# Small inputs in one array, decay masks first on ScalarE, part of the weight and modulation work on GpSimd

## What was changed

Seven things are changed together:

- The slopes, the condition vector and the q, k biases come as one host-made array `cols` in one transfer, ahead of everything else; six small transfers go. The third part of wqkv is loaded right behind the second, and the modulation weights go round three buffers instead of two.
- The decay factors and the masks' exponentials come first on ScalarE. The masks' arguments are no longer made by GpSimd: ScalarE takes `exp(scale * difc)` with one slope per instruction, 16 of 128x128 instead of 4 of 128x512.
- The hi parts of the k and v weights (`wqkv_hi(1)`, `wqkv_hi(2)`) are made by GpSimd.
- `mod_sum(3)` and `mod_sum(4)` (LN2's shift and scale) are made by GpSimd, in seven operations each, one ahead of slot 0 and one at the end of slot 0, in GpSimd's list ahead of the next tile's `ln1_rstd`.
- The state's decay `sdec` is one operation with a broadcast operand instead of four, and comes first on VectorE.
- TensorE does v tiles 0 and 1 right behind the eight q, k tiles, with the transposes of tiles 2 and 3 behind them.
- In slot 0 VectorE takes `guard`, then `att_lo(0)` and the q, k splits, with the scaling of the output weights between them; ScalarE makes the output weights' hi parts between the q, k tiles.

The core of the diff:

```diff
@@ -75,7 +75,7 @@
         wo_in = h2_f32[:, 6144:8192].rearrange("p (k n) -> p k n", k=KT)
-        wm_in = [h2_f32[:, 8192 + j * 2048:8192 + (j + 1) * 2048].rearrange("p (k n) -> p k n", k=KT) for j in range(2)]
+        wm_in = [h2_f32[:, 8192 + j * 2048:8192 + (j + 1) * 2048].rearrange("p (k n) -> p k n", k=KT) for j in range(3)]
         h2_last = (NT - 1) * H_TILE
@@ -99,7 +99,7 @@
         scl = [stage[:, i * 1024 + D:(i + 1) * 1024] for i in range(2)]
-        colsum = [stage[:, j * D:(j + 1) * D] for j in range(2)]
+        colsum = [stage[:, j * D:(j + 1) * D] for j in (0, 1, 0, 2, 3, 1)]
         idxi = stage[:, 1024:1024 + P].bitcast(I32)
@@ -271,12 +274,12 @@
         def _(sp):
-            sp.dma_start(cT, cond).then_inc(in_cond, 16)
+            sp.dma_start(cols_in, cols).then_inc(in_cols, 16)
             wm = wmod.rearrange("(k p) (s n) -> p k s n", p=P, s=6)
...
             def load_wmod(j):
-                wait(sp, colsum_done, j - 1)
-                sp.dma_start(wm_in[j % 2], wm[:, :, MODS.index(PIECES[j]), :]).then_inc(in_wmod[j % 2], 16)
+                wait(sp, colsum_done, j - 2)
+                sp.dma_start(wm_in[j % 3], wm[:, :, MODS.index(PIECES[j]), :]).then_inc(in_wmod[j % 3], 16)
@@ -293,24 +296,17 @@
             load_wq(1)
+            load_wq(2)
             load_x(1)
-            for r in range(R):
-                sp.dma_start(spart[HD * r:HD * r + HD, :],
-                             slopes_rg[r:r + 1, :].to_broadcast([HD, KT])).then_inc(in_small, 16)
-            row = slopes.rearrange("(a n) -> a n", a=1)
-            sp.dma_start(slp, row.to_broadcast([P, H])).then_inc(in_small, 16)
-            sp.dma_start(bqk, bqk_cols).then_inc(in_small, 16)
-            load_wq(2)
             load_wmod(2)
+            load_wmod(3)
             brow = bqkv.rearrange("(a n) -> a n", a=1)
...
             load_x(2)
-            load_wmod(3)
+            load_wmod(4)
             sp.dma_start(wo_in, wout.rearrange("(k p) n -> p k n", p=P)).then_inc(in_wout, 16)
-            load_x(3)
-            load_wmod(4)
-            for v in range(4, NU):
+            for v in range(3, NU):
                 load_x(v)
@@ -415,16 +412,28 @@
-            def mask_args(r):
-                out_ = mask_r[:, r, :].rearrange("p (g i) -> p g i", g=KT)
-                head = nsl.rearrange("p (g r) -> p g r", r=R)[:, :, r]
-                TT(out_, difc.unsqueeze(1).to_broadcast([P, KT, C]), head.unsqueeze(2).to_broadcast([P, KT, C]),
-                   ALU.mult).then_inc(mask_arg, 1)
+            def wqkv_hi(j):
+                pool.wait_ge(in_wq[j], 16)
+                for k in range(KT):
+                    TT(wqkv_hl[:, j, 0, k, :], wq_in[j][:, k, :], w_scale.to_broadcast([P, D]), ALU.mult).then_inc(wq_hi[1], 1)
+            def mod_sum(j):
+                pool.wait_ge(in_wmod[j % 3], 16 * (j // 3 + 1))
+                w = [wm_in[j % 3][:, k, :] for k in range(KT)]
+                for k in range(KT):
+                    ins = TT(w[k], w[k], sil[:, k:k + 1].to_broadcast([P, D]), ALU.mult)
+                    if k % 2 == 1:
+                        chained(ins)
+                        ins = TT(w[k - 1], w[k - 1], w[k], ALU.add)
+                chained(ins)
+                TT(colsum[j], w[0], w[2], ALU.add).then_inc(pool_sum_done, 1)
...
                 pool.wait_ge(exp_done, 6 + r + 1)
+                pool.wait_ge(const_done, 1)
                 m3 = mask_r[:, r, :].rearrange("p (g i) -> p g i", g=KT)
@@ -458,6 +467,8 @@
                     state(n)
+                if n == 0:
+                    mod_sum(4)
                 if n > 0:
@@ -467,13 +478,16 @@
             ln1_rstd(0, 2)
-            pool.wait_ge(const_done, 1)
-            for r in range(R):
-                mask_args(r)
+            wqkv_hi(1)
+            wqkv_hi(2)
+            mask_cut(0)
+            mask_cut(1)
             ln1_rstd(2, 2)
-            for r in range(R):
-                mask_cut(r)
+            mask_cut(2)
+            mask_cut(3)
             ln1_rstd(4)
+            pool.wait_ge(silu_done, 1)
+            mod_sum(3)
             pool.wait_ge(sdec_done, 1)
@@ -558,12 +572,14 @@
                     nc.scalar.activation(wqkv_hl[:, j, 0, k, :], wq_in[j][:, k, :], ACT.Copy,
-                                         scale=W_SCALE).then_inc(wq_hi, 1)
+                                         scale=W_SCALE).then_inc(wq_hi[0], 1)
...
-                act.wait_ge(mask_arg, r + 1)
-                nc.scalar.activation(mask_r[:, r, :], mask_r[:, r, :], ACT.Exp).then_inc(exp_done, 1)
+                for g in range(KT):
+                    ins = nc.scalar.activation(mask_r[:, r, g * C:(g + 1) * C], difc, ACT.Exp,
+                                               scale=nsl[:, g * R + r:g * R + r + 1])
+                ins.then_inc(exp_done, 1)
@@ -600,6 +616,10 @@
+            act.wait_ge(const_done, 1)
+            decay_exp()
+            for r in range(R):
+                mask_exp(r)
             wqkv_hi(0)
@@ -609,34 +629,15 @@
                 nc.scalar.copy(h1_hl[:, 0, k, 0:UT], h).then_inc(hhi_first, 1)
-            wqkv_hi(1)
-            act.wait_ge(in_small, 16 * 6)
-            act.wait_ge(const_done, 1)
             for i in range(8):
                 qk_out(0, i)
-                if i == 0:
-                    wqkv_hi(2)
-                elif i == 1:
-                    decay_exp()
-                elif i == 2:
-                    modulate1(2)
-                    mask_exp(0)
-                elif i == 3:
-                    mask_exp(1)
-                elif i == 4:
-                    mask_exp(2)
-                elif i == 5:
-                    modulate1(3)
-                    mask_exp(3)
+            modulate1(2)
             mod_rows(0)
+            modulate1(3)
...
                 pre, odd = divmod(n - PRE_SLOT, 2)
-                if n == 0:
-                    for k in range(KT):
-                        act.wait_ge(wo_f, k + 1)
-                        nc.scalar.copy(wo_hl[:, 0, k, :], wo_in[:, k, :]).then_inc(wo_hi, 1)
                 if 4 <= n + 3 < NCH:
@@ -658,6 +659,9 @@
                         qk_out(n // 2 + 1, i)
+                        if n == 0 and i < KT:
+                            act.wait_ge(wo_f, i + 1)
+                            nc.scalar.copy(wo_hl[:, 0, i, :], wo_in[:, i, :]).then_inc(wo_hi, 1)
                 if n == 4:
@@ -745,7 +749,9 @@
-            dve.wait_ge(in_cond, 16)
+            dve.wait_ge(in_cols, 16)
+            V.tensor_scalar(nsp, spart, -1.0, None, ALU.mult)
+            V.tensor_scalar(nsl, slp, -1.0, None, ALU.mult).then_inc(const_done, 1)
             dve.wait_ge(silu_exp, 1)
@@ -753,10 +759,10 @@
-                dve.wait_ge(in_wmod[j % 2], 16 * (j // 2 + 1))
-                wait(dve, col_mm, (0, 0, 1, 2, 2, 3)[j])
-                wait(dve, mod_mm, (0, 0, 0, 0, 1, 1)[j])
-                w, t = wm_in[j % 2], colsum[j % 2]
+                dve.wait_ge(in_wmod[j % 3], 16 * (j // 3 + 1))
+                if j > 1:
+                    dve.wait_ge(col_mm, (1, 2)[j // 5])
+                w, t = wm_in[j % 3], colsum[j]
                 link0(V.tensor_scalar(t, w[:, 0, :], sil[:, 0:1], None, ALU.mult))
@@ -891,49 +897,44 @@
+            dve.wait_ge(exp_done, 1)
+            V.tensor_tensor(sdec[:, :].rearrange("p (g d) -> p g d", g=KT), ones[:, :].rearrange("p (g d) -> p g d", g=KT),
+                            bdec.unsqueeze(2).to_broadcast([P, KT, HD]), ALU.mult).then_inc(sdec_done, 1)
             stats1(0, 2)
...
             mod_sum(1)
-            wq_split(0, range(2))
+            wq_split(0)
             columns(0)
-            wq_split(0, range(2, KT))
-            dve.wait_ge(in_small, 16 * 6)
-            V.tensor_scalar(nsp, spart, -1.0, None, ALU.mult)
-            V.tensor_scalar(nsl, slp, -1.0, None, ALU.mult).then_inc(const_done, 1)
             for k in range(KT):
...
                                 ALU.subtract).then_inc(hlo_first, 1)
-            stats1(2, 2)
             wq_split(1)
...
             split_qk(0, 0)
+            split_qk(0, 1)
+            wq_split(2, range(1))
+            split_qk(0, 2)
+            wq_split(2, range(1, 2))
+            split_qk(0, 3)
+            wq_split(2, range(2, KT))
+            stats1(2, 2)
+            split_qk(0, 4)
+            split_qk(0, 5)
+            split_qk(0, 6)
+            mod_sum(2)
+            split_qk(0, 7)
             normalise1(2)
             normalise1(3)
-            split_qk(0, 1)
-            wq_split(2, range(2))
-            split_qk(0, 2)
-            wq_split(2, range(2, KT))
-            split_qk(0, 3)
+            dve.wait_ge(in_rows, 32)
+            v_out(0)
             lo1(2)
-            for g in range(KT):
-                ins = V.tensor_scalar(sdec[:, g * HD:(g + 1) * HD], ones[:, 0:HD], bdec[:, g:g + 1], None, ALU.mult)
-            ins.then_inc(sdec_done, 1)
-            split_qk(0, 4)
-            mod_sum(2)
-            split_qk(0, 5)
```

(96 more changed lines are left out.)

## The program it belongs to

```python
mod = (silu(c) @ wmod).reshape(1, 6, 1, 512)      # c: (1, 512), wmod: (512, 3072)
sa, ca, ga, sb, cb, gb = (mod[:, j] for j in range(6))
ga, gb = sign(ga) * max(|ga|, 0.25), sign(gb) * max(|gb|, 0.25)
h = layernorm(x) * (1 + ca) + sa
q, k, v = split(h @ Wqkv + bqkv)                  # 16 heads of 32
# block decays, from slopes s[h] and position i in a block:
#   scores[i, j] *= exp(-s * (i - j)) for i >= j, else 0
#   q_decay = exp(-s * i), k_decay = exp(-s * (block - i)), state *= exp(-s * block)
x = x + ga * (lightning_attn(q, k, v) @ Wout + bout)
h = layernorm(x) * (1 + cb) + sb
Wg, Wu, Wd = dequant_nvfp4(...)                   # gate, up: (4096, 512), down: (512, 4096)
x = x + gb * ((gelu_tanh(h @ Wg.T) * (h @ Wu.T)) @ Wd.T)
```

## Baseline

| | |
|---|---|
| time, median of 3 | 1231.51 us (1227.66 to 1232.6) |
| profiled execution | 1231.51 us, its span 1229.7 us |
| TensorE (PE) busy | 1186.7 us, 97% of the span |
| VectorE (DVE) busy | 929.8 us, 76% |
| ScalarE (ACT) busy | 589.9 us, 48% |
| GpSimd (POOL) busy | 343.9 us, 28% |
| mean granted TensorE clock | 0.994 |
| PE busy in 0 to 10, 10 to 20, ... 50 to 60 us | 0.00, 5.72, 7.25, 8.20, 8.96, 8.43 us |
| PE busy in 60 to 75 us, 75 to 100 us | 10.03, 24.52 us |
| granted clock in 20 to 30, 30 to 40, 40 to 50 us | 0.92, 0.91, 0.83 |

### One profiled run, no edit

One profiled execution on the slowest core, in us unless ns is written; L12 is line 12 of the kernel. 1 busy time (PEld: TensorE's weight loads), 2 busy tenths in 40 slices (PEclk: granted clock), 3 DMA queues, 4 the chain that ended last, 5 costly groups with the idle time before them and its releaser, 6 DMA issues.

```text
span 1229.7 us, 26696 instructions
## 1 busy us (share of the span) xinstructions
PE 1186.7 (97%) x10638; PEld 864.6 (70%) x10638; DVE 929.8 (76%) x1400; ACT 589.9 (48%) x1083; POOL 343.9 (28%) x399
## 2 busy tenths in 40 slices
PE   4889999999899999999999999999999999999998
PEld 3557666666777777777777777777777777777775
DVE  7878788877688768857885786688668857885555
ACT  5535456553555445444554554355445444544433
POOL 2322244443343114302520441044124303420000
PEclk9999999999999999999999999999999999999999
DMA  9310111113111001100110111011001100100001
GB/s 328 135 35 3 36 49 49 49 50 138 31 38 36 18 18 35 34 18 22 47 36 2 35 34 35 18 35 34 19 18 34 34 18 29 41 0 1 35 34 68
DMA packets 26655, 53.24 MB, mean 43 GB/s; under 512 B 2496, under 2 KB 4544, under 8 KB 26304
## 3 DMA queue, kind: packets, MB, share of 16 engines
q1 hardware_dynamic: 26560, 51.93, 12.6%
HBM read 44.06 MB, written 7.86 MB: 42 GB/s over the span
## 4 chain that ended last, share of the span: by engine, by line
PE 87%; DVE 8%; ACT 2%; POOL 1%; issue 1%; DMA 0%; SPq 0%; POOLq 0%; ACTq 0%; DVEq 0%
PE banks L1274 47%; PE banks L1088 12%; PE banks L1090 12%; PE banks L1089 12%; DVE mp L946 2%; PE banks L1080 1%; DVE ht L799 1%; DVE h L812 1%; PE banks L1213 1%; PE banks L1207 1%; DVE wa L806 0%; DVE stage L762 0%; PE banks L1075 0%; ACT banks L531 0%; DVE wb L832 0%
## 5 line engine op out<-in xcount | busy, mean ns | idle before, releaser
L1274 PE MATMUL banks<-h,wa 128*128 (+1 forms) x2688 | 300.7, 273 | 3.2 <-DVE mp L1036 3.2
L1274 PE MATMUL banks<-h,wb 128*128 (+1 forms) x2688 | 298.7, 273 | 0.4 <-issue 0.4
L1274 PEld LDWEIGHTS banks<-h,wa 128*128 128x128 f16 x2688 | 263.7, 98 | 41.5 <-DVE mp L1036 3.5
L1274 PEld LDWEIGHTS banks<-h,wb 128*128 128x128 f16 x2688 | 262.9, 98 | 38.0 <-issue 1.3
L1024 DVE TENSOR_TENSOR banks<-banks,mp 128x512 f32<-128x512 f32 x64 | 44.6, 697 | 166.0 <-ACT mp L686 166.0
L1040 DVE TENSOR_TENSOR mp<-mp 128x512 f16<-128x512 f32 x128 | 152.8, 1219 | 3.7 <-ACT mp L712 0.3
L444 POOL TENSOR_TENSOR wb<-ht,wb 128x896 f16<-128x896 f32 (+1 forms) x48 | 85.1, 1793 | 137.7 <-ACT wb L601 137.7
L695 ACT ACTIVATE mp<-banks 128x512 f32<-128x512 f32 x128 | 70.8, 596 | 100.7 <-DVE banks L1026 100.7
L1029 DVE SCALAR_TENSOR_TENSOR mp<-mp,banks 128x512 f32<-128x512 f32 x128 | 82.2, 683 | 46.4 <-ACT mp L695 46.4
L398 POOL TENSOR_TENSOR ht<-ht 128x256 f32<-128x256 f32 x28 | 20.3, 726 | 306.0 <-DVE ht L874 306.0
L1088 PE MATMUL banks<-wa 128*128 128x256 f16 (+1 forms) x320 | 97.3, 304 | 8.9 <-DVE wb L832 6.2
(11 more groups left out here) (165 smaller groups left out, 1832.2 us busy)
## 6 DMA issues: line engine op xcount, KB each, us to landing
stage<-codes SPq DMA_DIRECT2D x48, 256.0 KB
stage<-scales SPq DMA_DIRECT2D x48, 256.0 KB
h<-wmod SPq DMA_DIRECT2D x6, 1024.0 KB, 7.0
xs<-x SPq DMA_DIRECT2D x8, 512.0 KB, 7.9
out<-xs SPq DMA_DIRECT2D x16, 256.0 KB, 2.2
wa<-w SPq DMA_DIRECT2D x1, 3584.0 KB, 13.6
h<-wqkv SPq DMA_DIRECT2D x3, 1024.0 KB, 10.6
w<-wb SPq DMA_DIRECT2D x4, 448.0 KB, 2.9
```

The lines of the kernel that those rows point to most:

```text
L1274: ins = T_.matmul(out_, w[ws], h[hs], start=start and m == 0 and th == 0 and k == 0, stop=False, skip_group_check=True)
```

## On the chip

New time over old: 1.0079, so slower.

The kernel after takes 1241.09 us (1239.75 to 1242.96), the kernel before 1231.51 us (1227.66 to 1232.6), each the median of 5 runs. The ratio is 1.0079, with a 95% interval of 1.0066 to 1.0091: slower by 9.6 us, where 4.5 us less was forecast. The range of the forecast ended at 1232.5 us.

What follows compares the result with a forecast made beforehand. The first 75 us, ahead of TensorE's busy stretch, were taken to bound the gain: about 3.5 us surviving to the output projection plus up to 1 us from slot 1's sums, 1231.5 - 4.5 = 1227.0 us, range 1221 to 1232.5 us.

Steps and rivals of the forecast that it cites:

- The stretch that matters: Whole kernel: only the first 75 us matter; behind them TensorE is busy nearly all the time.
- The pace of slot 0: Slot 0: VectorE loses a modulation sum (0.47 + 2.33 us), takes over guard's 2.3 us; its splits go at ScalarE's pace.
- The gate: Slot 0: output weights' lo parts wait for tile 5's square root, end near 67 us, hold the projection; about 3.5 us survive.
- The prologue: Ahead of slot 0: 5.4 us come off the ScalarE and VectorE chain; the k decay at 49.60 us starts 4.5 us earlier.
- roughly hide: Prologue: GpSimd's about 4 x 1.17 us for each hi part roughly hides behind the first q, k tiles.
- The sums taken off VectorE in slot 1: Slot 1: VectorE loses 2.8 us of sums, which adds up to 1 us of gain.
- The named danger: Slots 1 and 2: tile 6's delayed normalisation idles TensorE, costing the 4.5 us gained plus 3 to 5: 1235 us; slower 0.09.

## Looking back

### Why the forecast was wrong

The main cause of the 9.6 us is the interleaving of slot 0. ScalarE's copy of part i of the output weights was put between its evacuations of tiles i and i + 1, and VectorE's scaling of part i behind its split of tile i. That makes a loop in which each engine waits for the other: 2.79 us per tile for four tiles, where 1.31 to 1.48 us were measured with each copy one tile later. This interleaving put alone into the kernel before made it 8.6 us slower (1240.47 us); taking it alone out of the kernel after made that 7.6 us faster (1233.5 us). The loop is about half of that: with each copy one tile later and the order of the lists kept, the kernel took 1237.19 us, 3.9 us less. The other 3.7 us lie in the order itself, which puts tile 5's statistics and the lo parts of the output weights behind six splits; what of it goes through which wait was not taken apart further.

The forecast of 1227 us missed by 14.1 us. With the interleaving undone 6.5 us of the miss are left (1233.5 us): that is the gain forecast for the rest of the change, which did not come.

- The stretch that matters. The forecast said that only the first 75 us count and that TensorE is busy behind them. Of the kernel before this was so, and from slot 2 on the shift between the two kernels stays at 9.8 us. The loss itself reaches past 75 us: TensorE waited until 78.52 us, and 4.9 of the 9.8 us came between the mask products of slots 1 and 2 (75.74 and 98.93 us).
- The pace of slot 0, the step that failed. The forecast said that VectorE's splits "go at ScalarE's pace", and let 1 us of the gain be lost on the way to the output projection. It followed no turn of waits between the two engines. ScalarE's work for a tile is 1.4 us, but the two lists were chained in turn, so the pace was the sum of both, 2.79 us. With the later copy the lo parts and slot 1's k decay came 5.3 us earlier, though the time fell by 3.9 us only.
- The gate. The forecast had the lo parts of the output weights wait for tile 5's square root behind all this, end near 67 us, and hold the first output projection. The mechanism was right and its input wrong: they ended at 78.5 us, and the projection started at 78.52 us, not 3.5 us earlier than before but 7.3 us later. With the lo parts put ahead of that square root the kernel took 1238.61 us, about 2.5 us less, and the projection waited for slot 1's k decay instead.
- The clock. The forecast had no term for it. TensorE waited 5.9 us for the last split and 6.8 us for the lo parts, and then the granted clock was 0.53 from 78 to 84 us: the first matmul of the projection took 0.61 us and not 0.38, and eleven of the twelve behind it 0.43 us and not 0.22, about 2.5 us together. The 7.3 us by which the projection started late and these 2.5 us are the 9.8 us of the shift.
- The prologue, the term of 4.5 us, which failed too. The forecast took 5.4 us off its chain and kept 4.5. The mask product of slot 0 came 0.6 us earlier in the two profiles, and at equal clock the gain is gone: with TensorE's clock at 1.00 from 41 to 47 us, the new prologue reached slot 0's k decay at 49.48 and 49.26 us in two profiles, the old one (in the kernel before with the interleaving put in) at 47.25 us. The estimate left out what GpSimd's work does to VectorE: the four splits of the k weights took 5.97 us beside GpSimd's multiplications and 2.48 us without them, and the k decay came at 47.44 us, at the same clock, when these were put back on ScalarE. That they "roughly hide" counted GpSimd's own 4.7 us only. In the Trainium skill, the page "SBUF — State Buffer", section "SBUF: two separate sides", says of the port pair that VectorE and GpSimd share that it "is an **exclusive lock**, not a bandwidth split", taken by a VectorE operation with two SBUF inputs against a GpSimd operation that reads SBUF. The trace agrees that the two slow each other: two of these splits took 3.20 us in the chain, against 1.24 us for two of the four that took 2.48; whether by a lock or by sharing, these rows do not decide. TensorE also waited 3.2 us for the normalised tile 2 behind v tile 0, and 3.7 us for slot 0's k decay behind tile 3; the old order of these tiles was not tried in the new kernel.
- The sums taken off VectorE in slot 1. The forecast gave them up to 1 us. With the interleaving undone the mask products of slots 1 and 2 are 18.04 us apart, before 18.23 us: 0.2 us.
- The named danger. The forecast's way to the other side was tile 6's normalisation, delayed by the modulation sum on GpSimd and leaving TensorE idle. (Its own terms, 67 and 8.2 us, give about 75 us for the square root, not 78.) The square root came at 87.65 us, but mostly because everything ahead of it was late: with the interleaving undone it came at 76.81 us, and the kernel, with the sum still on GpSimd, was at 1233.5 us. VectorE waited 2.6 us for it in the kernel after, and TensorE had other work: from 78.52 to 110 us its longest wait was 0.3 us. The direction was named, for another reason.

What is open is the 1.6 us between the kernel with the interleaving undone (1233.5 us) and the one before (1231.86 us beside it). The profiles at equal clock point at GpSimd's work beside VectorE, about 2 us. The run that took back both, the interleaving and GpSimd's hi parts, took 1232.79 us, 0.7 us less and not clear of noise, and it put other work of GpSimd beside VectorE. So the cause of this part is not shown.

### What to carry to other kernels

Before two in-order engines' lists are interleaved, follow one full turn of waits through both: if A needs B's item i before it gives B item i + 1, the pace is the sum of both engines' work and not the longer. Shifting one of them by a single item broke the loop here (1.31 to 1.48 us per tile instead of 2.79), but gave back only half of the loss, because what stood behind the tiles in the lists stayed late. When work goes to an idle engine, count what it does to the neighbours' operations and to what stands behind it in its list, not its own duration alone.

### What the runs showed of the hardware

A TensorE wait of 3.2 us at about 40 us was followed by the full clock in the profile of the kernel after (1.00 from 41 to 47 us) and by the lower one in that of the kernel with the interleaving undone (0.54), though both have the same prologue. In the row below of the latter (41 to 47 us, columns as above) 17 matmuls fill the six microseconds; v tile 1 took 5.1 us instead of 2.6, and slot 0's k decay came 2.3 us later.

```profile
41.00:47.00 6.00, 6.00 (x17) 2.56 (x17) 2.22 (x6) 2.06 (x5) 1.53 (x3) 0.54 0.47 166
```

Two more kernels have this prologue: with the copy one tile later slot 0's k decay started at 50.17 us (clock 0.72 from 41 to 47 us), with the lo parts first at 49.26 us (1.00). The old prologue shows the same spread: 49.60 us in the kernel before (0.72), 47.25 us with the interleaving alone put in (1.00). So single profiles of one prologue differed by 2.5 us, and most of it goes with the clock; a marker in one of them is worth no more than that, unless the clocks are compared with it.

GpSimd's operations beside VectorE's made VectorE's longer in two places: four splits took 5.97 us instead of 2.48, and two normalisations 2.88 us instead of 1.01.
